# Second attention: the mask of query tile 0 moved into 52 unused rows of the stacks of q and k

## The diff under test

The scores of query tile 0 take their mask from the stacks. Rows 72 to 124 of the k stack hold the distinct rows of the mask of queries 0 to 127 (one row for each kind), and rows 72 to 124 of the q stack hold a 1 where a query has that kind, for queries 0 to 127 alone. The rows of the maxima move from 96 to 125. Query tile 1 keeps its product with the identity, for keys 200 to 255; in the turned scores the product stays for keys 128 to 255, over queries 128 to 199 in place of 78 to 199. Two of the three stacks are filled from tables by VectorE, where there were memsets; the third gets its rows from stack 0 by DMA, in place of memsets by GpSimd. As `pe_sq` now reads the rows of the maxima too, these are zeroed by a DMA from DRAM for each batch from 2 on.

```diff
+def mask_rows(mask):
+    first, last = 9 * HD, P - 3
+    q_rows, k_rows = np.zeros((P, SEQ), np.float32), np.ones((P, SEQ), np.float32)
+    k_rows[first:last] = 0
+    kinds, kind = np.unique(mask[:P], axis=0, return_inverse=True)
+    assert len(kinds) <= last - first
+    k_rows[first:first + len(kinds)] = kinds
+    q_rows[first + kind.reshape(-1), np.arange(P)] = 1
+    return q_rows, k_rows
...
-    MAXROW = 96
+    MAXROW, SQ_ROWS = (P - PARTS, P) if MASKED else (96, 96)
...
         def pe_sq(pe, s, i):
                 pe.wait_ge(got[r], GOT * (b // STACKS + 1))
+                if MASKED and b >= 2:
+                    pe.wait_ge(wiped[r], 16 * (b // STACKS + 3 if r == 2 else b // STACKS))
...
-                if MASKED:
-                    lo, hi = first_key[i], key_end[i]
+                by_product = MASKED and i == 1
+                if by_product:
+                    lo, hi = first_key, key_end[i]
                     nc.tensor.matmul(bank[:, :, lo:hi], m.identb[:], a.mask_q[:, i:i + 1, lo:hi]...
...
-                    ins = nc.tensor.matmul(bank[:, g, 0:key_end[i]], q_stack[0:MAXROW, r, h, i * P:(i + 1) * P],
-                                           k_stack[0:MAXROW, r, h, 0:key_end[i]], start=(g == 0 and not MASKED), stop=True,
+                    ins = nc.tensor.matmul(bank[:, g, 0:key_end[i]], q_stack[0:SQ_ROWS, r, h, i * P:(i + 1) * P],
+                                           k_stack[0:SQ_ROWS, r, h, 0:key_end[i]], start=(g == 0 and not by_product), stop=True,
...
         def pe_st(pe, s, i):
-                if MASKED:
-                    hi = end_query[i]
-                    nc.tensor.matmul(bank[:, :, lo:hi], m.identb[:], a.mask_k[:, i:i + 1, lo:hi].to_broadcast([P, 2, hi - lo]),
+                by_product = MASKED and i == 1
+                if by_product:
+                    hi = end_query
+                    nc.tensor.matmul(bank[:, :, P:hi], m.identb[:], a.mask_k[:, i:i + 1, P:hi].to_broadcast([P, 2, hi - P]),
...
         def sp_gets(sp, b):
+            if MASKED and b >= 2:
+                sp.dma_start(q_stack[MAXROW:P, r, :, :].rearrange("p h t -> p (h t)"), zero_rows).then_inc(wiped[r], 16)
+
+        def sp_mask_rows(sp, r):
+            sp.dma_start(q_stack[STACK:MAXROW, r, :, :].rearrange("p h t -> p (h t)"),
+                         q_stack[STACK:MAXROW, 0, :, :].rearrange("p h t -> p (h t)")).then_inc(wiped[r], 16)
+            sp.dma_start(k_stack[STACK:P, r, :, :].rearrange("p h t -> p (h t)"),
+                         k_stack[STACK:P, 0, :, :].rearrange("p h t -> p (h t)")).then_inc(wiped[r], 16)
...
         def dve_clear(dve, i):
-                ins = nc.vector.memset(q_stack[:, r, half, :].bitcast(F32), 0.0)
+                ins = nc.vector.tensor_copy(q_stack[:, r, half, :], a.mask_q[:, 0:1, :].to_broadcast([P, HALF, SEQ]))
...
-                ins = nc.vector.memset(k_stack[:, r, half, :].bitcast(F32), PAIR_OF_ONES)
+                ins = nc.vector.tensor_copy(k_stack[:, r, half, :], a.mask_k[:, 0:1, :].to_broadcast([P, HALF, SEQ]))
...
         def sp_first(sp):
+            if MASKED:
+                sp.wait_ge(k["clear"], 1)
+                sp.dma_start(zero_rows, q_stack[MAXROW:P, 0, :, :].rearrange("p h t -> p (h t)")).then_inc(k["zr"], 16)
+                sp.wait_ge(k["zr"], 16)
             sp_puts(sp, 0)
             sp_gets(sp, 0)
...
                 puts(1)
                 gets(1)
+                if MASKED:
+                    sp_mask_rows(sp, 2)
                 if first:
                     maxima(0, 0)
                 puts(2)
...
                     pool_parts(pool, 1)
-                    if MASKED:
-                        clear_stack(STACKS - 1)
```

More of the change, by code:

```diff
@@ L1184, in attention @@
     if MASKED:
-        first_key = [int(np.flatnonzero(~allowed[i * P:(i + 1) * P].all(0))[0]) for i in range(KT)]
-        end_query = [int(np.flatnonzero(~allowed[:, i * P:(i + 1) * P].all(1))[-1]) + 1 for i in range(KT)]
+        first_key = int(np.flatnonzero(~allowed[P:2 * P].all(0))[0])
+        end_query = int(np.flatnonzero(~allowed[:, P:2 * P].all(1))[-1]) + 1
     order = []
@@ L1216, in attention @@
         k = sems(nc, own, "lp xn xtp xt stats power qp qe kp ke vp ve rot full p0 p1 rest p2 put0 put1 got0 got1 got2 zero vz bias sq mx ms0 ms1 "
-                          "mtp0 mtp1 mc0 mc1 maxed0 maxed1 clear st ex pv oc to rs nm tu tc out xa", f"{name}_")
-        put, got = (k["put0"], k["put1"]), (k["got0"], k["got1"], k["got2"])
+                          "mtp0 mtp1 mc0 mc1 maxed0 maxed1 clear st ex pv oc to rs nm tu tc out xa wipe0 wipe1 wipe2 zr", f"{name}_")
+        put, got, wiped = (k["put0"], k["put1"]), (k["got0"], k["got1"], k["got2"]), (k["wipe0"], k["wipe1"], k["wipe2"])
+        zero_rows = nc.dram_tensor(f"{name}_zero_rows", (PARTS, HEADS * SEQ), BF16, kind="Internal").ap() if MASKED else None
         q_dram = nc.dram_tensor(f"{name}_q_parts", (2, PARTS, HD, HEADS, SEQ), BF16, kind="Internal").ap()
@@ L1305, in pe_st @@
                     ins = nc.tensor.matmul(bank[:, g, lo:], k_stack[:, r, h, i * P:(i + 1) * P], q_stack[:, r, h, lo:],
-                                           start=(g == 0 and not MASKED), stop=True, skip_group_check=True)
+                                           start=(g == 0 and not by_product), stop=True, skip_group_check=True)
             ins.then_inc(k["st"], 1)
@@ L1357, in sp_gets @@
             sp.wait_ge(put[b % 2], PUT * (b // 2 + 1))
-            if b < STACKS:
+            if b < (STACKS - 1 if MASKED else STACKS):
                 sp.wait_ge(k["clear"], 2 * (r + 1))
+            elif b < STACKS:
+                sp.wait_ge(k["clear"], 2)
             else:
@@ L2638, in lay_out @@
     mask = np.where(allowed_pairs(), 0, NEG).astype(np.float32)
+    q_rows, k_rows = mask_rows(mask)
     same = np.arange(P) % PG
@@ L2650, in lay_out @@
         "head_rows": (np.arange(P)[:, None] // MHD == np.arange(MH)[None, :]).astype(np.float32),
-        "mask_q": mask.reshape(2, P, SEQ).transpose(1, 0, 2),
-        "mask_k": mask.T.reshape(2, P, SEQ).transpose(1, 0, 2),
+        "mask_q": np.stack([q_rows, mask[P:]], axis=1),
+        "mask_k": np.stack([k_rows, mask.T[P:]], axis=1),
         "m_q": g["L1_ffn_Wqkv"][0:DIM].T, "m_k": g["L1_ffn_Wqkv"][DIM:2 * DIM].T, "m_v": g["L1_ffn_Wqkv"][2 * DIM:].T,
```

## The computation

```python
pos = jnp.arange(T); chunk = pos // 100                     # T = 256
allowed = (chunk[None, :] <= chunk[:, None]) | (pos[None, :] <= pos[:, None] + 50)
scores = jnp.einsum('bqhd,bkhd->bhqk', q, k)
scores = jnp.where(allowed[None, None], scores, neg)
attn = softmax(scores); out = jnp.einsum('bhqk,bkhd->bqhd', attn, v)
```

## The kernel as it stood

| | |
|---|---|
| time, 3 runs | 1174.3 us (1172.8 to 1179.13) |
| profiled execution: its own time, span | 1178.28 us, 1177.0 us |
| granted TensorE clock, mean | 0.905 |
| busy over the span: PE, PEld, DVE, ACT, POOL | 902.4, 556.7, 790.0, 519.4, 521.1 us |
| second attention: first and last score matmul | 816.3 us, 988 us |
| 880 to 900 us: PE, DVE, ACT, POOL busy, granted clock, DMA share | 17.60, 12.46, 9.31, 4.72 us of 20, 1.00, 0.40 |
| 826 to 836 us: PE, DVE busy, granted clock, DMA share | 6.58, 7.24 us of 10, 0.66, 0.60 |
| 724 to 734 us (expert loop with the memsets of the stacks): PE, DVE busy, clock | 9.80, 7.65 us of 10, 1.00 |

### Profiler output for the unedited kernel

How to read it: one execution, slowest core, us unless ns; L and a number is a source line. 1 busy time by engine, 2 the same in 40 slices (tenths; PEclk the granted TensorE clock), 3 DMA queues, 4 the chain that set the end, 5 groups by cost and what they waited for, 6 DMA issues and landing times. The chain is left out here.

```text
span 1177.0 us, 17881 instructions
## 1 busy us (share of the span) xinstructions
PE 902.4 (77%) x6006; PEld 556.7 (47%) x6006; DVE 790.0 (67%) x1652; ACT 519.4 (44%) x1014; POOL 521.1 (44%) x411
## 2 busy tenths in 40 slices
PE   3798888687883885888887948954888988884993
PEld 1233343333562363555544638832555664463981
DVE  6799999997246458777747766456766654775335
ACT  2777767441322311555566732220344445772220
POOL 2598989894033525454002036753221201112672
PEclk9898989798997897899998988975799998997997
DMA  6532413203700014434203011213524310001122
GB/s 232 189 119 72 134 56 123 68 1 95 191 2 1 1 50 112 123 83 107 73 2 143 2 39 42 53 46 94 136 69 122 84 43 2 1 1 45 44 47 79
DMA packets 69952, 86.02 MB, mean 73 GB/s; under 512 B 5696, under 2 KB 57896, under 8 KB 67176
## 3 DMA queue, kind: packets, MB, share of 16 engines
q1 hardware_dynamic: 66920, 78.84, 23.2%
q0 software_dynamic: 2944, 6.04, 1.9%
HBM read 65.30 MB, written 19.14 MB: 72 GB/s over the span
## 5 line engine op out<-in xcount | busy, mean ns | idle before, releaser
L1600 DVE TENSOR_REDUCE at_max<-psum 128x4 f32<-128x1024 f32 (+1 forms) x128 | 147.6, 1163 | 85.6 <-PE psum L1278 85.4
L1692 ACT ACTIVATE at_e<-psum 128x1024 f32<-128x1024 f32 (+1 forms) x128 | 122.8, 960 | 102.7 <-PE psum L1305 102.1
L456 POOL TENSOR_TENSOR h_state<-h_state,c_rows 128x1024 f32<-128x1024 f32 x64 | 151.5, 2383 | 19.3 <-DVE h_state L539 17.7
L539 DVE TENSOR_TENSOR_SCAN h_state<-psum,h_state 128x1024 f32<-128x1024 f32 x64 | 144.4, 2282 | 1.9 <-ACT psum L734 0.4
L288 POOL TENSOR_TENSOR ln_rstd<-ln_var_eps,minus_half 128x4 f32<-128x4 f32 x37 | 39.5, 1068 | 219.4 <-DVE ln_var_eps L281 219.4
L598 PE MATMUL psum<-h_state,ident 128*128 128x512 f32 x256 | 125.5, 621 | 1.6 <-POOL h_state L456 1.5
L734 ACT ACTIVATE psum<-delta,pack_early 128x510 f32<-128x510 f32 x128 | 82.4, 679 | 55.7 <-DVE h_state L539 55.5
L1305 PE MATMUL psum<-at_q_stack,at_k_stack 128*128 128x256 bf16 (+1 forms) x512 | 81.1, 271 | 7.5 <-DVE at_max L1600 7.3
L1278 PE MATMUL psum<-at_k_stack,at_q_stack 96*128 96x256 bf16 (+1 forms) x512 | 84.9, 282 | 1.3 <-DMA at_k_stack<-at_k_parts 1.3
L2336 ACT ACTIVATE ex_h_t<-psum 128x512 f32<-128x512 f32 x46 | 27.5, 598 | 126.3 <-PE psum L2249 126.3
L1319 PE MATMUL psum<-at_e,at_v 128*32 128x256 f32 (+1 forms) x1024 | 78.7, 381 | 0.5 <-ACT at_v L1707 0.3
(11 more groups left out here) (328 smaller groups left out, 2134.5 us busy)
## 6 DMA issues: line engine op xcount, KB each, us to landing
c_rows<-bc_rows_scratch SPq DMA_DIRECT2D x32, 512.0 KB, 4.0
at_k_parts<-at_qk_parts SPq DMA_DIRECT2D x48, 192.0 KB, 6.4
at_q_stack<-at_q_parts SPq DMA_DIRECT2D x48, 192.0 KB
at_k_stack<-at_k_parts SPq DMA_DIRECT2D x16, 576.0 KB
toeplitz<-kernel_scratch SPq DMA_DIRECT2D x8, 1024.0 KB, 11.2
b_rows<-bc_rows_scratch SPq DMA_DIRECT2D x20, 256.0 KB, 5.2
e_w<-in_m_w_dram SPq DMA_DIRECT2D x2, 2048.0 KB, 10.3
at_q_parts<-at_qk_parts SPq DMA_DIRECT2D x16, 192.0 KB, 3.9
```

Source lines behind the costliest of these rows:

```text
L456: nc.gpsimd.tensor_tensor(h, h, cs[:, n:n + 1, :].to_broadcast([P, CH, BANK]), ALU.mult)\
L539: nc.vector.tensor_tensor_scan(h, decay_banks(unit).rearrange("p c t -> p (c t)"), h, 0.0, ALU.mult, ALU.add).then_inc(s["ss_h"], 1)
L1600: nc.vector.tensor_reduce(mx[:, i, GS * j:GS * j + GS], slot_heads(("sq", s, i))[:, :, 0:key_end[i]], AX.X, ALU.max).then_inc(k["mx"], 1)
L1692: nc.scalar.activation(e[:, s % 2, i, :, lo:], slot_heads(unit)[:, :, lo:], ACT.Exp, scale=SCALE).then_inc(k["ex"], 1)
```

## Timing with the edit

The kernel now needs 0.71% more time.

The change makes the kernel slower: 1184.05 us (median of 20 runs, 1177.73 to 1189.62) against 1173.99 us for the kernel before (20 runs, 1168.26 to 1182.2), a ratio of 1.0071 with a 95% interval of 1.0051 to 1.009, which is 6 to 11 us. The profiled execution took 1183.91 us.

The account below looks back on a forecast made before the run. TensorE's queue was taken to bound the second attention: 12.1 us saved less 3.8 us (0.8, about 2 and 1) gives about 8 us, so 1166.0 us, range 1161.0 to 1173.0, with chance 0.68 of faster.

Parts of the forecast that it names:

- TensorE sets the pace of the attention, and a step loses 908 columns, 12.1 us in all: Second attention, TensorE's queue: each step of four heads loses 0.38 us of mask products, 12.1 us over 32 steps.
- About 2.8 us of them are waited away, in the first five steps and between waits for the maxima: Second attention: 0.8 us goes while the first five steps fill VectorE's queue, about 2 us between waits for maxima.
- 0.9 MB of mask rows ahead of the first maxima cost 1 us: SP queue: copying mask rows into the third stack, ahead of the first maxima and batch 2's parts, costs 1 us.
- VectorE's copies in the expert loop cost nothing: Expert loop, bound by TensorE: eight memsets of 0.91 us become bf16 copies, free up to some 1.2 us each.
- The way to a slower kernel that was named, copies of 2.3 us: Expert loop: copies take 2.29 us each, adding 10.6 us for a time of 1177 us; chance of slower 0.08.
- The zero rows are stored while SP would wait anyway: SP queue: storing the zero rows adds no time, because SP would be waiting then anyway.

## Looking back

### Why the prediction was wrong

**The forecast was faster by 8 us, to 1166.0 us; the kernel became slower by 0.71% (0.51 to 0.9%), from 1173.99 to 1184.05 us.** The cause is one DMA: the copy of the mask rows of the q stack into the third stack has 53 rows of 8 KB, and the chip puts all of it on one of its 16 DMA engines. That engine starts a row every 0.31 us (26 to 27 GB/s), which makes about 16 us for 53 rows, and the DMAs behind it in the SP queue are held up with it. So the first maxima, issued at 830.4 us, let TensorE go on only at 850.7 us, after a wait of 12.9 us that the kernel before did not have. With the same rows issued as 48 and 5 this wait was gone, and the kernel took 0.996 of the time before (0.9942 to 0.9979) in place of 1.0071. With the 56 rows of the k stack issued as 53 and 3 as well, not a byte more, the wait was 27.0 us and the time 1202.24 us (one run).

The Trainium skill, "DMA: Bandwidth & Descriptors", section "Why a DMA increments its semaphore by 16 and not by 1", has the rule: a copy gets the largest number of engines up to 16 that divides its slowest dimension, and they are the lowest-numbered ones. By that page 53, a prime, gets one, 56 gets 14, 48 gets 16, and two copies of 53 share an engine. The trace agrees: rows one at a time at a share of 6.8% with 53 rows, none of that with 48 and 5, and a doubled wait with two copies of 53. How many engines the 56 rows had, no row shows by itself.

Step by step, where the stage is the second attention from the first load of a stack to the start of its last exponential:

- *TensorE sets the pace of the attention, and a step loses 908 columns, 12.1 us in all.* Right in the main. With the products alone taken out of the kernel before (and so the mask of query tile 0 left out), it took 0.9897 of its time (0.9871 to 0.9923), 9 to 15 us less. The forecast took the granted clock as full from 840 us on, but in the kernel before it was 0.84 from 840 to 860 us and 0.98 from 860 to 880 us.
- *About 2.8 us of them are waited away, in the first five steps and between waits for the maxima.* Right in kind, but too large in the trace: without the products the stage was 10.7 us shorter, which leaves 1.4 us, and TensorE's wait ahead of the mask products of the keys until VectorE had its maxima grew from 4.4 to 5.8 us. The whole times can't tell 1.4 from 2.8 us.
- *0.9 MB of mask rows ahead of the first maxima cost 1 us.* This is the step that failed. It priced bytes against free bandwidth (a DMA share of 0.6) and took for granted that a copy is spread over the engines. The copies cost 17.6 us in the stage (187.4 us, against 169.8 without them): 15.0 for the single engine (187.4 against 172.4 with 48 and 5 rows) and 2.6 for the copies when they are spread. Of the 15.0 us, 13.3 had gone by when the first turned scores began (43.1 us into the stage, against 29.8), and 12.9 of these are the wait. The other 1.7 us fall behind it, where TensorE was granted half clock for about 12 us, against about 5 us with 48 and 5 rows. What the clock cost was not tried by itself.
- *VectorE's copies in the expert loop cost nothing.* Right, with 0.69 us each against 0.91 us of the memsets, and a loop that took 70.6 us, against 69.7 us before and 70.8 us in the run without the products, which has the memsets. The way to a slower kernel that was named, copies of 2.3 us, was not the one that came. The Trainium skill, "VectorE: DVE Perf Modes", section "The perf-mode tier table (the rule you actually need)", has 693 ns for a bf16 copy of 2048 elements within SBUF; the trace agrees with 688 and 698 ns, though the source here repeats one row of 256 elements eight times.
- *The zero rows are stored while SP would wait anyway.* Right: their store was issued at 776.0 us, and the first parts were ready at 803.3 us.

The measured parts add up: 180.4 us before, less 10.7 us for the products, plus 17.6 us for the copies is 187.3 us, and the stage after the change took 187.4 us. That is 7.0 us more than before, and the whole time shows 6 to 11 more. With 48 and 5 rows the stage is 8.0 us less than before, where the whole time shows 2.5 to 6.8 us less. The one profiled execution of that kernel (1164.35 us) was its fastest, but it was ahead mostly outside the stage, whose first load came at 802.3 us against 807.8 us before the change. What makes up the rest of the gap is open.

### What to carry to other kernels

Before a DMA is priced by its bytes, look at its number of rows: 53 rows of 8 KB took about 16 us on one engine, and what stood behind them in the queue waited; with the same rows as 48 and 5 the wait was gone. A table of 52 or 53 rows is best cut or padded so that its outer dimension is a multiple of 16, the more so ahead of a small DMA that an engine waits for; of this, only the cut into 48 and 5 was tried here. In a profile the sign is a queue whose issues suddenly take microseconds (10.13 in place of 1.59) while the DMA share is near one sixteenth.

### What the runs showed of the hardware that was not expected

- A DMA on a single engine holds up the issuing of later ones: SP spent 10.13 us on three DMAs that otherwise took 1.59 us. With two copies of 53 rows it spent 17.96 us on them, and 12.34 us on the three DMAs of the maxima, which took 2.03 us with one such copy:

```profile
835.33 12.34 SPq L1517 DMA_DIRECT2D at_q_stack<-at_max_rows  x3
847.83 0.40 SPq L1367 DMA_DIRECT2D at_q_parts<-at_qk_parts  x1
848.28 17.96 SPq L1369 DMA_DIRECT2D at_k_parts<-at_qk_parts  x3
```

- One engine moved rows of 8 KB within SBUF at one per 0.31 us, 26 to 27 GB/s, in both kernels in which such a copy ran on one engine.
- The stall cost somewhat more than its length: the stage lost 15.0 us, where the wait for the first maxima was 12.9 us.
